# An SSM scan tower on eight cores: the convolution on TensorE instead of VectorE, and dt's second half broadcast by DMA in f32

**Profile.** The page is one execution under the profiler, slowest core; times in us unless marked ns, Lnnn a source line. Parts: engine busy times, 40 slices in busy tenths (PEclk is TensorE's granted clock), DMA queues, the critical chain, the costliest instruction groups (busy, mean ns, idle before and its releaser), DMA issues.

```text
span 733.2 us, 15763 instructions; the slowest of 8 cores (726.4 to 733.2 us)
## 1 busy us (share of the span) xinstructions
PE 625.9 (85%) x5106; PEld 336.3 (46%) x5106; DVE 634.0 (86%) x1331; ACT 501.4 (68%) x833; POOL 520.1 (71%) x682
## 2 busy tenths in 40 slices
PE   1626867898998998998989998998989898989998
PEld 0412422244554544554644554454545454435567
DVE  6335998999999999999999999999999997998851
ACT  1343885578685888678776878588777878657732
POOL 3264699867887689867977598758987597766620
PEclk9866997699999999999999999999999999989999
DMA  6352322420234122330434023421333023400000
GB/s 176 81 124 63 57 66 61 77 42 3 74 82 79 26 64 63 72 47 17 108 62 72 18 65 79 71 31 41 87 69 60 15 71 84 80 21 2 1 15 15
DMA packets 61209, 42.89 MB, mean 58 GB/s; under 512 B 26648, under 2 KB 55560, under 8 KB 60104
## 3 DMA queue, kind: packets, MB, share of 16 engines
q1 hardware_dynamic: 57736, 36.81, 23.8%
q10 hardware_dynamic: 2880, 4.56, 2.0%
q0 software_dynamic: 512, 0.53, 0.6%
HBM read 22.40 MB, written 19.40 MB: 57 GB/s over the span
## 4 chain that ended last, share of the span: by engine, by line
PE 54%; DVE 18%; issue 7%; POOL 3%; ACT 2%; another core or an unknown queue 0%; DVEq 0%; ACTq 0%; POOLq 0%
PE Y L1641 12%; PE DT L1616 7%; DVE HR L1296 6%; PE U L1593 5%; DVE V L1286 5%; DVE HR L1278 4%; PE BA L1555 4%; PE DT L1620 4%; PE FA L1420 2%; PE FB L1520 2%; PE BA L1520 2%; POOL V L758 2%; PE BA L1420 2%; PE FB L1420 1%; PE BA L1523 1%
## 5 line engine op out<-in xcount | busy, mean ns | idle before, releaser
L758 POOL TENSOR_TENSOR V<-AR,HR 128x256 f32<-128x256 f32 x510 | 400.4, 792 | 137.6 <-DVE HR L1278 69.6
L1278 DVE TENSOR_TENSOR HR<-V,U 128x256 f32<-128x256 f32 x512 | 211.9, 414 | 25.2 <-PE U L1593 10.3
L820 ACT ACTIVATE AR<-DT,ACOL 128x512 f32<-128x512 f32 x255 | 172.3, 684 | 40.7 <-PE DT L1616 38.6
L1296 DVE TENSOR_TENSOR HR<-V,U 128x512 f32<-128x512 f32 x256 | 173.6, 678 | 0.0
L1641 PE MATMUL Y<-HR,CS 128*32 128x256 f32 x2048 | 152.3, 399 | 0.0
L820 ACT ACTIVATE DT<-DT,ACOL 128x512 f32<-128x512 f32 x159 | 105.0, 661 | 59.8 <-PE DT L1620 58.6
L1593 PE MATMUL U<-RM,LS 32*128 32x256 bf16 x1024 | 103.3, 280 | 35.6 <-DVE HR L1278 32.8
L1616 PE MATMUL DT<-DTR,SEL 128*128 128x512 bf16 x255 | 101.0, 403 | 18.7 <-DVE V L1286 12.7
L1286 DVE TENSOR_TENSOR V<-DT,HR 128x512 f32<-128x512 f32 x159 | 108.3, 681 | 5.5 <-ACT DT L820 5.3
L1620 PE MATMUL DT<-DTR,SEL 32*128 32x512 bf16 x255 | 100.2, 397 | 8.3 <-ACT AR L820 7.1
L820 ACT ACTIVATE ER<-DT,ACOL 128x512 f32<-128x512 f32 x96 | 65.9, 687 | 40.2 <-PE DT L1620 40.2
(11 more groups left out here) (154 smaller groups left out, 827.3 us busy)
## 6 DMA issues: line engine op xcount, KB each, us to landing
RM<-rows_x SPq DMA_DIRECT2D x32, 144.0 KB
RM<-rows_x SPq DMA_DIRECT2D x60, 72.0 KB
rows_x<-HI SPq DMA_DIRECT2D x16, 192.0 KB, 2.3
rows_x<-MID SPq DMA_DIRECT2D x16, 192.0 KB, 2.3
rows_x<-LO SPq DMA_DIRECT2D x16, 192.0 KB, 2.3
LS<-rows_b SPq DMA_DIRECT2D x32, 72.0 KB
LS<-rows_b SPq DMA_DIRECT2D x60, 36.0 KB
W<-in_w ACTq DMA_DIRECT2D x2, 1024.0 KB, 7.5
```

The costliest lines, as they stand in the source:

```text
L758: tt(V[:, 0, cols], AR[:, T % A_RING, cols], HR[:, (t - 1) % H_RING, 0, cols], ALU.mult).then_inc(v_pool_done, 1)
L820: return nc.scalar.activation(dst, src, func, **kw)
L1278: tt(HR[:, T % H_RING, 0, cols], V[:, 0, cols], u_bank(T, 0)[:, cols], ALU.add).then_inc(h_pool_done if g == 0 else h_done, 1)
L1296: tt(HR[:, t % H_RING, 1], V[:, 1], u_bank(T, 1)[:, :], ALU.add).then_inc(h_done, 1)
```

**Timings so far.**

| | before |
|---|---|
| time, median of 3 runs | 732.09 us (lowest 732.07) |
| profiled execution, own time | 734.99 us |
| its span, slowest core | 733.2 us (cores 726.4 to 733.2) |
| TensorE busy | 625.9 us, 85% |
| VectorE busy | 634.0 us, 86% |
| ScalarE busy | 501.4 us, 68% |
| GpSimd busy | 520.1 us, 71% |
| moved by DMA | 42.89 MB, mean 58 GB/s |
| mean granted TensorE clock | 0.953 |

**Task.**

```python
h = emb_table[x] @ proj_w.T                      # x (64, 256) ids; h (64, 256, 256)
# attention-like part, on layernorm(h)
xn = layernorm(xin) * ln_g + ln_b
x_main, z = split(xn @ W_in.T)                   # 256 channels each
xc = depthwise_causal_conv(x_main, conv_w)       # 4 taps, each channel by itself
x_conv = silu(xc + conv_b)
dt = softplus(x_conv @ W_dt.T + b_dt)            # (b, s, 256)
Bm = x_conv @ W_B.T;  Cm = x_conv @ W_C.T        # (b, s, 64)
def step(h, t):                                  # h (b, 256 channels, 64 states)
    h = exp(A * dt[t][..., None]) * h + x_conv[t][..., None] * Bm[t][:, None, :]
    return h, (h * Cm[t]).sum(states) + x_conv[t] * Dp
y = scan(step) * silu(z)
h = h + y @ W_out.T + xin
# then h = h + ffn(layernorm(h)): 256 -> 1024 -> 256 with exact gelu, b1, b2 and small
# input-made additions to both weights, times scale
```

**Change tried.**

- The four taps of the convolution become eight f32 products on TensorE a unit (128 channels x 4 taps x 2), with diagonal weights made on the host and summed in the PSUM bank FB. ScalarE's silu reads that bank and adds the bias. ScalarE's first piece and VectorE's six pieces go.
- dt's second half no longer passes through bf16 rows and TensorE. After `dt_post` it is written once in f32 to DRAM, and ScalarE's queue loads it back in chunks of two steps, each row broadcast to 64 partitions (128 x 4 KB, 512 KB a chunk), four chunks ahead, in a ring of six. ScalarE's exp reads this tile and writes its result to the PSUM bank of the step (after the first half's exp has read that bank) or, in the steps of EVICTED, in place.
- EVICTED has 18 of 32 steps instead of 12. The dt splits in bf16 cover only the first 64 partitions.
- The two gathers of a unit are issued in separate slots, and the slot tables of all engines are new.

```diff
-E_RING = 4
+CHUNK = 2
+D_CHUNKS = 6
+AHEAD = 4
 LORA_ROWS = 4 * S
 WRITES = 2 * PARTS
+NEAR = PH * NB * Q
...
 LATE_STEPS = {
-    "pe": ["xm", "z", "dt", "bc", "xt"],
-    "act": ["xnT", "xm", "cv0", "silu_x", "silu_z", "dtx", "na", "e", "bc", "cs", "xt", "hi_xb", "ln", "mid_xb",
+    "pe": ["xm", "z", "cv", "dt", "bc", "xt"],
+    "act": ["xnT", "xm", "silu_x", "silu_z", "dtx", "na", "e", "bc", "cs", "xt", "hi_xb", "ln", "mid_xb",
             "hi_dt", "mid_dt"],
-    "dve": ["carry"] + [f"cv{tap}{k}" for tap in (1, 2, 3) for k in "ab"] + ["wl", "dt"],
+    "dve": ["carry", "wl", "dt"],
...
-SP_LATE = {"hi": 22, "mid": 23, "lo": 28, "hi_dt": 28, "mid_dt": 29, "lo_dt": 29, "rows0a": 29, "decay0": 29,
-           "rows0b": 29, "decay1": 29}
-SP_NEXT = {"rows1": 2}
-POOL_EARLY = {"gather": 0, "rs1": 25, "hres0": 26, "hres1": 27, "rs2": 27}
-POOL_LATE = {"w": 14, "r1_xb0": 17, "r1_xb1": 17, "cl0": 18, "cl1": 19, "lo_xb0": 19, "lo_xb1": 21, "r1_dt": 22,
+SP_LATE = {"hi": 13, "mid": 26, "lo": 26, "wide": 27, "rows0a": 27, "hi_dt": 27, "mid_dt": 27, "lo_dt": 29,
+           "decay0": 30, "rows0b": 31, "decay1": 31}
+SP_NEXT = {"rows1": 0}
+POOL_EARLY = {"gather0": 1, "gather1": 9, "rs1": 25, "hres0": 26, "hres1": 26, "rs2": 28}
...
+ACT_LATE = {"xnT0": 0, "xnT1": 0, "xm0": 8, "xm1": 8, "silu": 15, "dtx": 20, "na": 20, "e": 22, "bc": 24, "cs": 25,
+            "xt": 28, "hi_xb": 28, "ln": 34, "mid_xb": 38, "hi_dt": 41, "mid_dt": 45}
...
+DVE_LATE = {"carry": 9, "wl": 36, "dt": 39}
...
+PE_LATE = {"xm0a": 0, "xm0b": 0, "xm1a": 0, "xm1b": 4, "z0a": 4, "z0b": 5, "z1a": 6, "z1b": 6, "cv0a": 9, "cv0b": 10,
+           "cv0c": 10, "cv0d": 12, "cv1a": 12, "cv1b": 15, "cv1c": 15, "cv1d": 15, "dt0a": 17, "dt0b": 17,
+           "dt1a": 18, "dt1b": 18, "bt": 21, "bca": 22, "bcb": 22, "xt": 25}
...
-PE_DT0 = [5, 7, 6, 6, 7, 6, 6, 6, 7, 6, 7, 6, 6, 6, 5, 6, 6, 8, 7, 5, 6, 6, 6, 7, 5, 6, 6, 6, 6, 6, 6, 7]
-
-PE_DT1 = [4, 6, 4, 4, 5, 4, 4, 4, 4, 3, 4, 4, 4, 3, 4, 4, 3, 5, 4, 4, 5, 5, 4, 5, 4, 4, 5, 4, 5, 4, 4, 5]
-
-PE_Y = [-2, -3, -2, -4, -2, -3, -3, -1, 0, -1, -1, -1, -1, 0, -1, -1, -6, -4, -4, -2, 0, -7, -5, -3, -2, 0, -4, -2,
-        -2, -4, -3, -1]
-
-ACT_A0 = [1, 3, 3, 4, 6, 7, 6, 6, 4, 3, 5, 5, 4, 3, 3, 3, 3, 5, 5, 5, 5, 6, 7, 8, 8, 5, 6, 6, 4, 2, 2, 1]
-
-ACT_A1 = [0, 1, 2, 3, 5, 6, 5, 4, 3, 2, 3, 2, 2, 2, 2, 2, 2, 3, 3, 3, 4, 5, 4, 6, 5, 4, 4, 2, 1, 1, -2, 0]
-
-EVICTED = [2, 6, 8, 15, 16, 17, 20, 21, 24, 25, 29, 31]
+PE_DT0 = [6, 5, 6, 7, 7, 8, 8, 10, 7, 8, 9, 6, 5, 5, 5, 5, 6, 5, 7, 7, 6, 8, 6, 8, 7, 8, 6, 5, 5, 5, 5, 6]
+
+PE_Y = [-3, -4, -4, -2, -4, -6, -4, -5, -4, -5, -3, -4, -2, -3, -1, -1, -6, -4, -4, -2, -1, -5, -4, -2, -2, 0, -4,
+        -2, -2, 0, -2, 0]
+
+ACT_A0 = [3, 3, 3, 5, 5, 6, 6, 5, 5, 6, 8, 4, 3, 4, 4, 5, 4, 5, 5, 3, 4, 3, 2, 4, 4, 6, 5, 4, 4, 5, 4, 3]
+
+ACT_A1 = [1, 1, 2, 4, 3, 5, 5, 6, 2, 4, 5, 2, 2, 3, 5, 4, 5, 3, 2, 3, 3, 3, 5, 6, 3, 5, 3, 2, 3, 3, 2, 1]
+
+EVICTED = [1, 2, 3, 4, 5, 6, 7, 8, 14, 16, 17, 18, 19, 21, 22, 23, 24, 27]
...
-        CONVW = sb("CONVW", [128, K2, TAPS])
+        CONVD = sb("CONVD", [128, K2, TAPS, 128])
...
-        DTR1 = sb("DTR1", [128, PH, Q, D], BF16)
-        SEL1 = sb("SEL1", [128, 128], BF16)
+        DTW = sb("DTW", [128, D_CHUNKS, CHUNK, PH * D])
         AR = sb("AR", [128, A_RING, PH * D])
-        ER = sb("ER", [128, E_RING, PH * D])
...
+        def wide_dt(T):
+
+            return DTW[:, T // CHUNK % D_CHUNKS, T % CHUNK]
+
+        def wide_count(n):
+
+            return (n // 2 + 1) * (PH * 16)
+
         def evicted(T):
 
             return T % TU in EVICTED
 
         def decay(T):
 
-            return ER[:, T % E_RING] if evicted(T) else dt_bank(T)[:, :]
+            return wide_dt(T) if evicted(T) else dt_bank(T)[:, :]
...
-        def load_dt1(queue, par, h):
-
-            for b in range(NB):
-                x = xs[par, NPROD:NPROD + PARTS, h].rearrange("r (g b q) d -> b r g q d", b=NB, q=Q)[b]
-                row = dt_tile(h) + PARTS * b
-                queue.dma_start(DTR1[row:row + PARTS].rearrange("r g q d -> r g (q d)"),
-                                x[:, PH:G].rearrange("r g q d -> r g (q d)")).then_inc(decay1_rows[h], 16)
...
-                        sp.dma_start(xs[par, NPROD + i, h],
-                                     part[:, XB + h * D:XB + (h + 1) * D]).then_inc(dts_written[par][h], 16)
+                        sp.dma_start(xs[par, NPROD + i, h, 0:NEAR],
+                                     part[0:NEAR, XB + h * D:XB + (h + 1) * D]).then_inc(dts_written[par][h], 16)
                 return write
+
+            def write_wide(n, first=False):
+
+                late(sp, None, n, first).after("dve", "dt")
+                for g in range(PH):
+                    rows = slice(NEAR + NB * Q * g, NEAR + NB * Q * (g + 1))
+                    sp.dma_start(ds[n % 2, :, :, :, g].rearrange("h b q d -> (b q) h d"),
+                                 PKDT[rows]).then_inc(wide_written[n % 2], 16)
...
             def load_decay(h):
 
@@ -525,13 +530,10 @@
                     sp.wait_ge(dts_written[par][h], dts_count(n))
                     if first:
                         sp.wait_ge(zeroed_dve, 1)
-                        sp.wait_ge(zeroed_rows, 3)
                     else:
                         if n > 1:
-                            sp.wait_ge(dt_ready[0], (n - 1) * TU - 1)
-                        sp.wait_ge(dt_ready[1], (n - 1) * TU + (h + 1) * Q - 1)
+                            sp.wait_ge(dt_ready, (n - 1) * TU - 1)
                     load_dt0(sp, par, h)
-                    load_dt1(sp, par, h)
                 return load
...
-            def gather(n, first=False):
-                c = early(pool, "pool", n, first)
-                c.after_previous("pe", "embT")
-                stand(pool, "pool")
-                for h in range(T2):
+            def gather(h):
+
+                def step(n, first=False):
+                    c = early(pool, "pool", n, first)
+                    c.after_previous("pe", "embT")
+                    stand(pool, "pool")
                     nc.gpsimd.indirect_dma_start(
                         out=EMB[:, h, :], out_offset=None, in_=table,
                         in_offset=bass.IndirectOffsetOnAxis(ap=IDX[:, T2 * n + h:T2 * n + h + 1], axis=0),
                     ).then_inc(emb_loaded, 16)
+                return step
...
-            def conv0(k):
-                def step(n, first=False):
-
-                    c = late(act, "act", n, first)
-                    c.after("act", "xm")
-                    c.after_previous("dve", "dt")
-                    last = f(CV[0][:, k], XM[:, k, :, TAPS - 1:], ACT.Identity, scale=CONVW[:, k, TAPS - 1:TAPS],
-                             bias=CONVB[:, k:k + 1])
-                    if k == K2 - 1:
-                        c.done(last)
-                return step
-
             def silu(n, first=False):
 
                 c = late(act, "act", n, first)
                 use(ACT.Silu)
-                c.after("dve", "cv3b")
+                c.after("pe", "cv")
                 if not first:
                     act.wait_ge(y_done, Y_CREDIT + (n - 1) * TU + 1)
                 for k in range(K2):
                     last = f(XCT[:, k, :].rearrange("p (h s q) -> p h s q", h=T2, q=Q),
-                             by_token(CV[1][:, k]), ACT.Silu)
+                             by_token(FB[:, k * TOK:(k + 1) * TOK].rearrange("p (s t) -> p s t", s=S)), ACT.Silu,
+                             bias=CONVB[:, k:k + 1])
...
             def softplus_exp(n, first=False):
                 c = late(act, "act", n, first)
                 c.after("act", "na")
+                c.after_previous("dve", "dt")
                 c.done(f(DEX, DNA[:], ACT.Exp, scale=-1.0))
...
             def split_hi(cols, name):
+                rows = slice(0, NEAR if name == "dt" else 128)
+
                 def step(n, first=False):
                     c = late(act, "act", n, first)
                     if name == "xb":
@@ -942,14 +935,16 @@
                                 act.wait_ge(dts_written[(n - 1) % 2][h], dts_count(n - 1))
                     else:
                         c.after("dve", "dt")
-                    c.done(f(HI[:, cols], PK[:, cols], ACT.Copy))
+                    c.done(f(HI[rows, cols], PK[rows, cols], ACT.Copy))
...
-                act.wait_ge(dt_ready[0], T)
+                act.wait_ge(dt_ready, T)
                 if T > A_RING:
                     act.wait_ge(v_pool_done, pool_part(T - A_RING, PH - 1))
                 f(AR[:, T % A_RING], dt_bank(T)[:, :], ACT.Exp, scale=ACOL[:, 0:1]).then_inc(a_ready[0], 1)
@@ -1013,10 +1008,10 @@
 
                 if T == 0:
                     return
-                act.wait_ge(dt_ready[1], T)
-                if evicted(T) and T > E_RING:
-                    act.wait_ge(v_done, T - E_RING)
-                f(decay(T), dt_bank(T)[:, :], ACT.Exp, scale=ACOL[:, 0:1]).then_inc(a_ready[1], 1)
```

(187 more changed lines are left out.)

33 lines of the change are left out of this document (4 added, 29 removed), and 6 rows, old and new, of the table PE_BACK.

**Estimate beforehand.** The prediction took VectorE as the scan's first limit, with TensorE's queue close behind. 17 us less VectorE work plus 8 us smaller gaps made 25 us of gain, for a forecast of 708 us, range 692 to 730.

**After the run.** The kernel after takes 1584.51 us (median; 1582.18 to 1586.63) against 733.3 us before in the same comparison: 2.16 times the time, interval 2.155 to 2.169. Forecast were 708 us. One of the four runs behind the 733.3 us was a slow one, at 763.98 us, and the other three took 732.07 to 734.50 us.

The account below looks back on a forecast made before the run.

Parts of the forecast that it names:

- the cost of the traffic: Broadcast loads of dt's second half: 64 MB more, an estimated 28% of the DMA engines' time on top of 24%, fits.
- The rival that was named: Broadcast chunks collide with row loads or their issues delay ScalarE's exps: 5 us or more a unit, about 748 us; slower, chance 0.14.
- TensorE's gain: On TensorE, 255 dt products (100.2 us) go and 64 convolution products (about 25 us) come: net 75 us.
- VectorE's gain: On VectorE, 2.9 us of convolution less, 0.7 us back for SBUF decay reads: net 2.2 us a unit, about 17 us.
- nearly all of it on the path: In the scan, nearly all of the 25 us shortens the kernel, since no other engine is as full.
- its gaps shrink by another 8 us: VectorE's 3.5 us of gaps per 80 shrink by a quarter to a third, some 8 us over the scan.
- The start: Before the scan, the larger first load of weights may add one or two us.
- VectorE is the first limit: In the steady scan VectorE, busy 76.5 of 80 us, limits first; TensorE follows at 74.1 us.
- the expected 25 us: Whole gain over the scan: 17 us of VectorE work plus 8 us of its gaps.

**Why the prediction was wrong.**

**The failed step that made the outcome: the cost of the traffic.** The change loads dt's second half in 128 broadcast chunks of 512 KB, one for each two steps of the scan. The prediction took these 64 MB as a mean share of 16 DMA engines, 28% on top of 24%, and concluded that it fits. The packets never used 16. The chunk's source was written as 2 sequences x 64 copies x 4 KB, and with that shape two packets are in flight for 1241 of 1584 us: 64 packets of 0.169 us in each stream, 10.8 us by that count and 11.7 us measured, for two steps that before took 5.0 us. The load then paces the scan at 187 us a unit of 32 steps instead of 81, and as it is issued from ScalarE's own queue, an issue behind unfinished chunks holds ScalarE for up to 31.6 us, and with it the exps of both halves.

This is the main cause of the measured outcome. With the same bytes loaded by one DMA for each sequence, 64 rows outermost, the kernel took 746.6 us instead of 1584.5; with as many DMAs but 4 outermost 990.4; with 2 outermost but 128 different rows 1581.9, so the repeated reading of a row is not the cause. The Trainium skill, DMA: Bandwidth & Descriptors, section "Why a DMA increments its semaphore by 16 and not by 1", says that the number of DMA engines is the largest one up to 16 that divides the slowest dimension, other than 1, of source and destination alike. For 2 against 128 partitions it would be 2, for 4 against 64 it would be 4, for 64 against 64 it would be 16; the packets in flight in these traces agree: two, four, and up to 16 with 17 or 18 for 16 us.

The share itself was also too small, which mattered less: spread over 16, the same queue took 40.6% of the engines' time, since a packet took 277 ns there.

**The rival that was named was of the right kind and far too small.** The prediction's slower case had issues that hold ScalarE up ahead of the exps, and put 5 us a unit and 748 us on it. The holding up was real, but it was 107 us a unit, since it was priced as a collision and not as a rate.

**TensorE's gain was mis-sized, from 75 us to nothing.** The prediction took 255 removed dt products at their busy time of 0.39 us, 100.2 us, and 64 added convolution products at 0.38 us, 25 us. Both terms were off. A removed product, on 32 rows, overlaps with its neighbours: from its start to the next product's start there were only 133 ns in two middle units, 4.2 us a unit, about 34 us in all. And an f32 product has two records: the convolution has 128 of them, 234 ns each by the same count, 3.7 us a unit, 30 us in all. The input products U beside the removed ones then take 1.7 us a unit more by this count. In the changed kernel without its traffic TensorE was busy 627.1 us, against 625.9 before. The Trainium skill, TensorE: Matmul & The Clock Gate, "Part 3: Packing small matmuls — row/col tiling", says that products on different 32-row groups run concurrently, and "Why this matters for your kernels" that one such product alone takes as long as a full one. The trace of the kernel before agrees: a 32-row dt product, mostly started 10 ns behind a 32-row U product, was followed by the next U product after 106 ns (median), but by a 128-row product only after 304 to 317 ns; its busy time of 397 ns is that of the 128-row one (403 ns).

**VectorE's gain came out as forecast, by luck in its parts.** The forecast was 2.2 us a unit: 2.9 us of convolution gone, 0.7 us given back by more products that read their decay from SBUF. VectorE's busy time fell by 2.3 us a unit (77.3 to 75.0 in the changed kernel without its traffic). But the products that read SBUF took 913 ns where 799 were expected, so for all the second-half products the mean went from (13.6 + 9.6) / 32 = 0.725 us to (16.4 + 10.2) / 33 = 0.806 us, 2.6 us a unit given back; and about 2 us that nobody forecast came off VectorE's small pieces. The 799 ns were no price of one product either. In both traces most such products take 0.68 us, and some wait: before, 27 of 96 were over 0.76 us and averaged 1.05 us, without the traffic 61 of 144 averaged 1.12 us. All of these long ones started while a GpSimd instruction was running; products that started so with their decay in PSUM were never over 0.70 us. So what rose was how often VectorE's product met one of GpSimd's, and with 18 instead of 12 such steps in new tables it met more.

**The step from VectorE's work to the time failed: "nearly all of it on the path".** The prediction added VectorE's 17 us to the gain whole and let its gaps shrink by another 8 us, as TensorE was to leave the limit. TensorE did not leave it, and the gaps grew: without the traffic a middle unit took 79.5 us instead of 80.7, while VectorE's idle time in it went from 3.4 to 4.6 us. Between 100 and 650 us VectorE waited 32.5 us instead of 24.3, of which for TensorE's U 14.8 instead of 3.3 us. The start grew too: the scan's first exp began at 65.2 instead of 62.5 us, where one or two us were expected.

**"VectorE is the first limit" was only half true.** With the convolution alone moved to TensorE, VectorE lost 2.3 us a unit and the kernel became slower, 777.4 us against 732.8. TensorE's queue, at 92% busy, is as near the limit: TensorE's work grew by 4.6 us a unit, and the unit by about 5 us, or by 7.4 us where the granted clock was 0.96 instead of 1.00. That run also has table slots moved (the products of dt's projection two later, one of z's two earlier), so how much of its 44.6 us is order and how much is added work is not told apart.

**What was left of the expected 25 us.** With the load spread and then all but its first six chunks taken away, the changed kernel took 729.8 us, 0.4% less than before. So the slow load did not hide a gain of 25 us: with these tables there were 3. Whether other tables would bring out more was not tried. The well spread load costs 17 us more (746.6 against 729.8 us). Of this, traffic and the 244 further issues on ScalarE's queue (256 issues hold it 140 us in sum) were not told apart.

**What to carry to other kernels.**

Before a share of DMA bandwidth is taken from bytes, look at the outermost dimension of both access patterns: here it decided how many streams there were, and one small loop put outside the copies cut the rate of the load to a fifth (by the packets in flight, 48 against 242 GB/s) and doubled the kernel's time. A queue that also computes is a poor place for a load that may run behind, because an issue that finds earlier loads unfinished can stop its compute. Price a removed TensorE product by the time to the next product's start, not by its busy time, above all when it uses few rows. And where two engines are both over 90% busy, work that leaves only one of them is not yet time won.

**What the runs showed of the hardware.**

- A 4 KB packet from DRAM to SBUF took 169 ns on average in the run with two in flight, 179 ns with four, and 277 ns in the run with up to 16 (271 ns for the 2856 packets that had 16 in flight): eight times the streams gave about five times the rate (4 KB x 2 / 169 ns is 48 GB/s, 4 KB x 16 / 271 ns is 242 GB/s, an estimate for the time in which 16 are in flight).
- With the chunks in two streams, an issue on ScalarE's queue took 0.49 to 0.93 us when no chunk was outstanding and up to 31.6 us when two or three were, and the instructions behind it waited for it. With up to 16 streams no issue took over 1.54 us.
- Reading the same 4 KB row 64 times was no slower than reading 128 different rows (169 ns a packet in both).
- A VectorE product of 128x512 f32 with both operands in SBUF took 0.68 us, or up to 1.79 us when it began with over 0.13 us of a GpSimd instruction left (61 of 64 such were over 0.76 us); with one operand in PSUM none of 50 such was over 0.70 us.
